# A vision-transformer tower on one core: another order of the loop's VectorE and ScalarE statements, and the second phase's channels as 128 and twice 64

## The diff under test

In the loop VectorE takes its statements in another order: the first mix product comes ahead of the factor's start, and the factor ends (factor_end) before the embedding and the backward heads of the next turn. ScalarE's order changes too: keep_values comes first, copy_r comes ahead of the second copy of first_products, and similar moves. TensorE's order stays the same, but for the number of coefficient products (7 for 8).

In the second phase the channels lie as 128 rows and 64 rows twice, as in the loop. The products into the hidden layer take the 64 other channels as two matmuls of 64 rows each, one on each half of the array's rows. The output product's bias moves from an extra row of the matmul to VectorE's copy. Five transfers load each of y, gate and h instead of four. The clearing of spare rows (clear_weights, clear_rows) goes. Buffers of the second phase grow from 96 to 128 rows; the host's weight layouts follow.

```diff
...
             def halves(dst, src, loaded):
-                n = DA - HD
-                for to, of in ((dst[:, 0, :], src[0:HD, 0:TC]), (dst[0:n, 1, :], src[HD:DA, 0:TC]),
-                               *((dst[n:HD, 1, :].rearrange("p (a b t) -> p a b t", b=2, t=T)[:, :, u, :],
-                                   by_batch(src[DB * u:DB * (u + 1), TC:CW])) for u in range(2))):
-                    sp.dma_start(to, of).then_inc(loaded, 16)
+                sp.dma_start(dst[:, 0, :], src[:, COLS[0]]).then_inc(loaded, 16)
+                for v in range(2):
+                    for u in range(2):
+                        sp.dma_start(dst[DB * v:DB * (v + 1), 1, :].rearrange("p (a b t) -> p a b t", b=2, t=T)[:, :, u, :],
+                                     by_batch(src[DB * u:DB * (u + 1), COLS[1]])).then_inc(loaded, 16)
...
                 for half in range(2):
-                    last = two_halves(cpair(key)[0:HD, half, 0:TC], wo_s[:, :, HD * half:HD * (half + 1)], z_k[:, c % 2])
+                    for rows in range(2):
+                        last = mm(cpair(key)[:, half, 0:TC], wo_s[:, rows, DA * half:DA * (half + 1)], z[:, c % 2, rows], rows == 0, rows == 1)
...
                 for half in range(2):
-                    last = mm(cpair(key)[0:HD, half, 0:TC], blocks_s[:, 0:HD], sqc_k[:, half, :])
+                    last = mm(cpair(key)[:, half, 0:TC], blocks_s[:, :], sqc[:, half, :])
...
-                mm(cpair(key)[0:HD, 0, 0:TC], means_s[:, 0, 0:HD], x[:, 0, :], True, False)
-                mm(cpair(key)[0:HD, 0, 0:TC], means_s[:, 0, 0:HD], x[:, 1, :], False, True).then_inc(ringc_made, 1)
+                for half in range(2):
+                    last = mm(cpair(key)[:, 0, 0:TC], means_s[:, half, 0:DA], x[:, half, :], half == 0, half == 1)
+                last.then_inc(ringc_made, 1)
             def ffn_in(c, j):
                 key = ("fc", c, j)
@@ -920,20 +922,23 @@
                 wait_free(pe, ringc, key)
                 for n in range(2):
                     f = 2 * j + n
-                    last = two_halves(cpair(key)[:, n, 0:TC], wfc_s[:, :, 128 * f:128 * (f + 1)], hn_k[:, c % 2])
+                    mm(cpair(key)[:, n, 0:TC], wfc_s[:, 128 * f:128 * (f + 1)], hn[:, c % 2, 0], True, False)
+                for n in range(2):
+                    rows = block_rows(n)
+                    last = mm(cpair(key)[:, n, 0:TC], wfc_s[rows, FH + 128 * j:FH + 128 * (j + 1)], hn[rows, c % 2, 1], False, True,
+                              (DB * n, 0))
                 last.then_inc(ringc_made, 1)
...
                 for n, t0, nt in tokens(c):
                     dst = cpair(key)[0:nt, n // 2, D * (n % 2):D * (n % 2 + 1)]
                     for f in range(FC):
                         mm(dst, hact[:, f, t0:t0 + nt], wpr_s[:, f, :], f == 0, False)
-                    for half in range(2):
-                        last = mm(dst[:, HD * half:HD * (half + 1)], h1_k[:, c % 2, half, t0:t0 + nt], idb_s[:, half, :], False, half == 1)
+                    mm(dst[:, 0:DA], h1[:, c % 2, 0, t0:t0 + nt], ident_s[:, :], False, False)
+                    last = mm(dst[:, DA:D], h1[0:DB, c % 2, 1, t0:t0 + nt], ident_s[0:DB, 0:DB], False, True)
...
             for i in range(NC + 1):
                 c1, c2, c3 = iteration(i)
                 f = solve_of(i)
+                if f is not None:
+                    keep_values(f - 1)
                 if c3 is not None:
                     copy_forward(c3, 0)
                     copy_forward(c3, 1)
+                    copy_forward(c3, 2)
                 if c2 is not None:
                     lora_tanh(c2)
-                if c3 is not None:
-                    copy_forward(c3, 2)
                 nc.scalar.preload_act_table_set(LOGS)
+                if c1 is not None:
+                    square(c1)
                 if c3 is not None:
                     key_scales(c3)
-                if c1 is not None:
-                    square(c1)
-                if f is not None:
-                    keep_values(f - 1)
+                if f is not None:
                     left_sides(f)
-                    inverse_out(f)
                 if c1 is not None:
                     inverse_std(c1)
-                nc.scalar.preload_act_table_set(TANHS)
-                if c2 is not None:
-                    decay_tanh(c2)
+                if f is not None:
+                    inverse_out(f)
                 if c3 is not None:
                     key_parities(c3)
+                nc.scalar.preload_act_table_set(TANHS)
+                if c2 is not None:
+                    decay_tanh(c2)
                 if f is not None:
                     first_products(f, 0)
                 if c2 is not None:
                     copy_k(c2)
                     decay_exp(c2)
+                    copy_r(c2)
                 if f is not None:
                     first_products(f, 1)
                     second_solutions(f)
                     cross_products(f, 0)
-                if c2 is not None:
-                    copy_r(c2)
+                    cross_products(f, 1)
+                if c2 is not None:
                     decay_factors(c2, 0)
+                    gate_tanh(c2)
                     decay_factors(c2, 1)
-                if f is not None:
-                    cross_products(f, 1)
-                if c2 is not None:
-                    gate_tanh(c2)
+                    decayed_parities(c2, 0)
+                    decay_factors(c2, 2)
                 if f is not None:
                     cross_products(f, 2)
-                if c2 is not None:
-                    decayed_parities(c2, 0)
                 if c3 is not None:
                     copy_v(c3)
                 if f is not None:
                     copy_y(f, 0)
+                if c2 is not None:
+                    decay_factors(c2, 3)
+                if f is not None:
                     copy_y(f, 1)
-                if c2 is not None:
-                    decay_factors(c2, 2)
-                    decay_factors(c2, 3)
                 if c3 is not None:
...
                     y_rows(part), odd_s[:, :].unsqueeze(2).unsqueeze(3).broadcast_to([128, 2 - part, PP, T]), y_heads(key, part, 1)
                     ).then_inc(y_ready, 1)
-            def clear_weights():
+            def scale_weights():
                 embedding_over(dve)
-                for x in (wfc_s, wo_s, idb_s):
-                    nc.vector.memset(x[HD:128], 0.0)
-                nc.vector.memset(means_s[HD:128, 0, :], 0.0).then_inc(rows_zeroed, 1)
-
-            def scale_weights():
                 dve.wait_ge(ffnw_loaded, 16 * 9)
                 tt(aij[:, :], alph_s[:, 0:1].broadcast_to([NA, 128]), alph_s[:, 1:2].broadcast_to([NA, 128]), ALU.mult).then_inc(prep_done, 1)
...
-            def clear_rows():
-                mixes_over(dve)
-                for x in (sqc_k, z_k, sq2_k, hn_k):
-                    nc.vector.memset(x[HD:128], 0.0)
-                last = nc.vector.memset(h1_k[HD:128], 1.0)
-                last.then_inc(rows_zeroed, 1)
...
                 for n, _, nt in tokens(c):
-                    last = nc.vector.tensor_copy(osb[0:nt, n, :], cpair(key)[0:nt, n // 2, D * (n % 2):D * (n % 2 + 1)])
+                    last = tt(osb[0:nt, n, :], cpair(key)[0:nt, n // 2, D * (n % 2):D * (n % 2 + 1)], bias_s[0:nt, :], ALU.add)
...
@@ -1984,128 +1973,136 @@
                 c1, c2, c3 = iteration(i)
                 f, g = solve_of(i), factor_of(i)
                 n1, _, n3 = iteration(i + 1) if i + 1 < NC + 2 else (None, None, None)
+                if c2 is not None:
+                    product(c2, 0)
                 if g is not None:
                     factor_start(g)
-                    pivots(g, 18, 18)
+                if c2 is not None:
+                    product(c2, 1)
+                if g is not None:
+                    reciprocals(g, 18)
+                    update(g, 18)
+                if g is not None:
                     reciprocals(g, 17)
-                if c2 is not None:
-                    product(c2, 0)
-                if g is not None:
                     update(g, 17)
                     reciprocals(g, 16)
-                if c2 is not None:
-                    product(c2, 1)
+                    update(g, 16)
+                if c3 is not None:
+                    key_normalised(c3)
+                if g is not None:
+                    reciprocals(g, 15)
+                    update(g, 15)
+                    reciprocals(g, 14)
+                if c2 is not None:
                     mixed(c2, 0)
                 if g is not None:
-                    update(g, 16)
-                    reciprocals(g, 15)
-                if c3 is not None:
-                    key_normalised(c3)
-                if i == NC:
-                    clear_weights()
+                    update(g, 14)
                 if c2 is not None:
                     mixed(c2, 1)
```

(160 more changed lines are left out.)

109 lines of the change are left out of this document (49 added, 60 removed).

## The program it belongs to

```python
h = concat(cls_tok, patches @ W + b + pos)                  # 64 x 37 x 192
x = layernorm(h); dx = 0.5 * (left + right) - x             # neighbours in the sequence
m = tanh((x + dx * maa_x) @ w1)                             # five parts of 32
xw, xk, xv, xr, xg = (x + dx * (maa_n + m_n @ w2_n) for n in "wkvrg")
r, k, v, g = xr @ Wr, xk @ Wk, xv @ Wv, silu(xg @ Wg)
w = -exp(time_decay + tanh(xw @ dw1) @ dw2); cs = cumsum(w)
A = tril(r e^cs . k e^-cs) + triu(r e^-cs_b . k e^cs_b, 1)  # per head, 37 x 37, cs and cs_b less
                                                           # their middle, clipped at +-60
P = I + exp(clip(temp * kn . kn, -20, 20)); Pv = solve(P, v)
y = A @ Pv; yn = groupnorm_per_head(y) * ln_w + ln_b
h = h + (yn * g) @ Wo
hidden = gelu(layernorm(h) @ (w_fc * C0) + b_fc * c0b)      # 192 -> 768
out = h + hidden @ (w_proj * C1) + b_proj * c1b             # 768 -> 192
```

## The kernel as it stood

| what | value |
|---|---|
| median of 3 runs | 829.73 us (827.14 to 834.33) |
| profiled execution | 830.57 us, span 828.8 us, mean granted clock 0.858 |
| PE busy | 700.9 us (85%) |
| PEld busy | 544.3 us (66%) |
| DVE busy | 581.1 us (70%) |
| ACT busy | 387.8 us (47%) |
| POOL busy | 32.3 us (4%) |
| chain that ended last | PE 54%, DVE 27%, issue 8%, ACT 5%, DMA 3% |

### One profiled run, no edit

How to read it: one execution, slowest core, us unless ns; L and a number is a source line. 1 busy time by engine, 2 the same in 40 slices (tenths; PEclk the granted TensorE clock), 3 DMA queues, 4 the chain that set the end, 5 groups by cost and what they waited for, 6 DMA issues and landing times.

```text
span 828.8 us, 28548 instructions
## 1 busy us (share of the span) xinstructions
PE 700.9 (85%) x12434; PEld 544.3 (66%) x12434; DVE 581.1 (70%) x1752; ACT 387.8 (47%) x694; POOL 32.3 (4%) x43
## 2 busy tenths in 40 slices
PE   4988957998999898897898868699878889978967
PEld 3765634786786685685685656377656778857745
DVE  5565697898996997897897698553665488594220
ACT  1455625556646655565542643452415243452331
POOL 7000000000000000000000000000000000000000
PEclk9999976899898798898686659787889789897998
DMA  7122200200201102102210221301030003030010
GB/s 278 55 78 89 100 1 12 101 3 22 92 4 45 68 4 68 58 3 81 59 47 1 80 70 35 86 5 36 2 100 5 21 2 100 14 89 13 25 35 11
DMA packets 29476, 41.40 MB, mean 50 GB/s; under 512 B 16053, under 2 KB 25407, under 8 KB 29224
## 3 DMA queue, kind: packets, MB, share of 16 engines
q1 hardware_dynamic: 29352, 39.58, 15.0%
HBM read 25.02 MB, written 14.55 MB: 48 GB/s over the span
## 4 chain that ended last, share of the span: by engine, by line
PE 54%; DVE 27%; issue 8%; ACT 5%; DMA 3%; SPq 2%; DVEq 0%; ACTq 0%
PE bank L620 29%; PE bank L621 25%; DVE suo L1811 5%; DVE suo L1819 4%; DVE prod L1688 1%; DVE gm L1846 1%; DVE din_m L1863 1%; DVE at L1775 1%; DVE xs L1707 1%; ACT din_m L1231 1%; DVE pv L1878 1%; DMA yin<-y_spill 1%; SPq L542 1%; DVE rdiag L1804 1%; DMA gone_s<-in_gone 1%
## 5 line engine op out<-in xcount | busy, mean ns | idle before, releaser
L1811 DVE SCALAR_TENSOR_TENSOR suo<-suo,rdiag 128x342 f32<-128x342 f32 (+5 forms) x360 | 131.1, 406 | 0.5
L1819 DVE TENSOR_TENSOR suo<-suo 128x342 f32<-128x342 f32 (+5 forms) x360 | 108.2, 342 | 0.0
L621 PE MATMUL bank<-gm 32*32 32x19 f32 x3072 | 68.8, 223 | 23.9 <-issue 14.4
L621 PEld LDWEIGHTS bank<-gm 32*32 32x32 f32 x3072 | 66.5, 163 | 27.4 <-issue 18.6
L621 PEld LDWEIGHTS bank<-left,tx 64*64 64x64 f32 x1920 | 59.4, 138 | 8.0 <-issue 6.0
L621 PE MATMUL bank<-tx,left 64*64 64x53 f32 x1920 | 62.0, 221 | 3.0 <-ACT tat L1320 3.0
L621 PEld LDWEIGHTS bank<-tx,left 64*64 64x64 f32 x1920 | 59.3, 137 | 6.7 <-issue 6.3
L620 PE MATMUL bank<-hn,wfc_s 128*128 128x296 f32 x192 | 59.0, 465 | 5.0 <-DVE hn L1968 5.0
L621 PE MATMUL bank<-left,tx 64*64 64x38 f32 x1920 | 61.7, 228 | 0.2
L1246 ACT ACTIVATE tx<-bank,block_s 32x912 f32<-32x912 f32 (+1 forms) x28 | 28.6, 1043 | 67.5 <-PE bank L621 67.3
L620 PE MATMUL bank<-wpr_s,hact 128*128 128x192 f32 (+1 forms) x288 | 55.5, 346 | 3.3 <-ACT hact L1373 2.2
(11 more groups left out here) (188 smaller groups left out, 1217.6 us busy)
## 6 DMA issues: line engine op xcount, KB each, us to landing
at_spill<-at SPq DMA_DIRECT2D x8, 888.0 KB, 3.9
atc<-at_spill SPq DMA_DIRECT2D x8, 888.0 KB, 5.4
pat<-in_patches SPq DMA_DIRECT2D x8, 864.0 KB, 5.0
h_spill<-hbuf SPq DMA_DIRECT2D x8, 222.0 KB, 4.5
gate_spill<-th SPq DMA_DIRECT2D x8, 222.0 KB, 2.4
y_spill<-yT SPq DMA_DIRECT2D x8, 222.0 KB, 2.5
out<-osb SPq DMA_DIRECT2D x16, 96.0 KB
wproj_s<-in_wkvrg SPq DMA_DIRECT2D x1, 1152.0 KB, 8.0
```

The lines of the kernel that those rows point to most:

```text
L621: return nc.tensor.matmul(o, l, r, start=start, stop=stop, tile_position=at_tile)
L1811: stt(out=o_m[:, l, 0:N2 * k].rearrange("p (c i) -> p c i", i=k), in0=s_m[:, l, N2 + k, 0:k].unsqueeze(1).broadcast_to([128, N2, k]), scal ...
L1819: tt(rest, rest, o_m[:, l, 0:N2 * k].rearrange("p (c i) -> p c i", i=k), ALU.subtract).then_inc(fstep, 1)
```

## A guess before measuring

The prediction took VectorE and TensorE as both nearly full in the loop. It summed 4 (loop) + 10 (hidden layer) + 2 (clearing) - 3 (loads) = 13 us won, giving 817 us, from 799 to 838.

## On the chip

Change in run time: +1.1%.

The changed kernel takes 836.86 us (median of 12 runs, 832.15 to 843.1); the kernel before, on the same chips, 831.05 us. The ratio is 1.011 with a 95% interval of 1.0077 to 1.0144: the change makes the kernel about 1.1% slower. Every ratio here compares only executions within 1.5% of the fastest of their kernel, leaving slower ones out, so it is not the quotient of the two medians, which go over all of them (836.86 to 831.05 would be 1.007). The profiled execution took 836.67 us, with a span of 834.9 us at a mean granted clock of 0.849 (before: 828.8 us at 0.858).

What follows compares the result with a forecast made beforehand.

Steps and rivals of the forecast that it cites:

- 4 us won in the loop: Loop: new order wins part of some 8 us a turn, less two new waits; 4 us won in nine turns.
- 9 us won in the second phase: Second phase: 10 us from the hidden layer and 2 from clearing, less 3 for loads; 9 us won.
- 10 for the hidden layer: Second phase: overlapping pairs cut TensorE's hidden-layer products from 59.0 to 44 us; two thirds of 15 on the path, 10 us.
- 2 for the clearing: VectorE's clearing of spare rows goes, 4 us of work; 2 us won, as part was hidden.
- 3 lost on loads: Second phase: five loads replace four, adding 0.6 us for each of five exposed chunks; 3 us lost.
- the new waits: Loop: first mix product ahead of the factor's start, copy of r ahead of second solve copy; about 1 us each.
- the rival that the prediction named: Loop: copy of r waits for VectorE's third mix, costing 27 us in nine turns; 848 us; slower by over 1%: 0.20.

## Afterwards

### Why the prediction was wrong

The prediction was 817 us, 13 us faster; the kernel became slower (836.86 us; 831.05 for the kernel before on the same chips, a ratio of 1.011).

The main cause is one pair of ScalarE's statements that the prediction did not look at. The new order copies the factor's inverse out of PSUM, where TensorE leaves its results (inverse_out), behind the inverse deviation (inverse_std). The latter waits for the variance, which TensorE makes after the inverse. So the copy starts 4.6 us after the inverse is made, when TensorE has little left to do without it. In the fifth turn of the loop (i = 4) ScalarE sat idle for 6.53 us and TensorE waited 3.3 us; in this wait TensorE's granted clock fell to 0.50, for 10.3 us, and later in the turn VectorE's scan waited 4.0 us. The turns of i = 4 and i = 5, where the copy is four activations (4.2 us), grew from 57.5 and 60.5 us to 64.4 and 64.6 us. With this pair alone put back the changed kernel took 821.39 us, 0.990 of the kernel before in place of 1.011. With this swap alone in the kernel before, that kernel took 849.74 us, 1.025 of itself unswapped.

The prediction added up 4 us won in the loop and 9 us won in the second phase (10 for the hidden layer, 2 for the clearing, 3 lost on loads). Two steps of it failed. In the loop it listed the new waits and left this copy out, so that its cost stood in the sum at nothing: it was 11 us of the loop in the traces (377.4 us for 366.3 from the first factor to the one after the loop) and 15.5 us between the medians. And the second phase won nothing: from the factor after the loop to the end the layout alone took 352.4 us, the changed kernel 358.0 us and the kernel before 347.6 us. Without the first failure the kernel would still have won only 1%, and by the loop, not by the second phase.

Point by point:

- That the loop had little to win, "I count 4 us won in nine turns": the gain was there and larger. With the copy put back, the factor after the loop starts 14.7 us earlier than before (466.5 for 481.1 us). Some 4 us of that (the loop's last turn, i = 8, 69.3 for 73.7 us in the run with the layout alone) most likely come from the cleared weights and the coefficient product that the layout dropped. The factor ending ahead of the backward heads is the likely source of the rest, which was not separated. As changed, the lead was 4.3 us, near the 4 us forecast, but by luck: as a gain of about 15 less a loss of about 10.
- That the new waits would be the first mix product and the copy of r, each about 1 us: ScalarE does wait 5.9 us for r in each turn from i = 4 on, but with only the inverse's copy put back this wait stays and the kernel is faster. So the rival that the prediction named, 848 us by the copy of r, was a wrong mechanism; a loss came by another statement of the same engine.
- That the hidden layer would lose a quarter of its 59.0 us, 10 us of it on the path: it lost 5.5 us of TensorE's busy time. That pairs overlap was right; the step that failed is that changing between full products and pairs costs nothing. At full clock one chunk's layer took 5.76 us for 6.25, where a quarter would have left 4.69. Each of its changes between products of 128 rows and of 64 rows cost about 0.2 us.
- That the output's products stay as they were: unpriced, the identity products (which add h to the output) grew from 13.3 to 17.4 us, as one of the two now has 64 rows. Over all 128 rows they took 13.2 us. This eats most of the 5.5 us.
- That clearing would give 2 us and loads cost 3 us: the layout alone started the factor after the loop 2.1 us earlier than before (its loop was 4.3 us shorter, but began 2.1 us later), and then needed 352.4 us for 347.6 to the end. The loads' cost was small in itself (the fifth issue adds 0.9 us), but in the last chunk the longer wait, 3.23 us for 2.02, was followed by products at half clock: from the last factor's opening to the end each of the five kernels with the new layout took 127.3 to 128.4 us, each of the three with the old one 124.5.
- The second phase was to win 9 us. The layout alone took 834.61 us, 1.0048 of the kernel before (1.0000 to 1.0096). It won nothing, and most likely lost.

What stays open: the share of each part of the layout in its half per cent. The traces set the two layouts apart only behind the last factor's opening, by 2.8 to 3.9 us; between the factor after the loop and that opening they overlap (222 to 230 us with the new layout, 220 to 225 with the old). That the wait in the last chunk and the half clock after it make up this loss is therefore likely, but no run took the wait away. With the identity over all rows the layout alone did not get faster (1.0055, 0.9989 to 1.0120). A kernel with four loads in this layout, one with the hidden layer over all rows, and the new order with the copy put back in the old layout were not tried. Some 5 us of the difference between the traces of the changed kernel and the one with the copy put back lie behind the loop, where both run the same statements; 3.5 of them are in the first stretch there (68.2 for 64.7 us), at a granted clock of 0.69 for 0.76. The place of the copy does not set that: the changed kernel with only its identity products over all rows has the late copy too, and took 64.0 us there. What set that clock was not found.

### What to carry to other kernels

When statements of an in-order engine are moved, list for each one what it waits for and who waits for it, and look first for a statement whose input is ready but which now stands behind one whose input comes later: here one such pair decided the sign of a large change (0.990 or 1.011). A statement of an engine that is busy for under half of the span, like ScalarE here (47%), can set the time when the busiest engine waits for it. And price row tiles with the changes between tile shapes: of the 1.56 us that a quarter of the hidden layer would have saved in a chunk, the changes took back 1.07 us, and the identity products' change up to 0.19 us in each of their three groups.

### What the runs showed of the hardware

A wait of TensorE cost more than its length. In the fifth turn of the loop it waited 3.33 us; within this wait the granted clock fell to 0.50, and it stayed there for 10.3 us, so that the solve products behind it took 5.34 us for 2.99. At the last chunk's norm it waited 3.23 us and the first products ran at half clock, while before it had waited 2.02 us there and kept 1.00.

Matmuls of 64 rows among those of 128 can be slower than full ones over the same columns: two of the four identity instructions with 64 rows made the group take 0.75 us for 0.56. In the hidden layer two products on separate halves of the rows started 7 ns apart, but the steps between starts grew from 0.249 us to 0.34 and 0.35 us around each change of shape, about 0.2 us a change.
